# Score pieces of 128 queries by two heads, and an FFN worked by tile of 128 rows with its gates shut inside PSUM

## The diff under test

A score piece is now 128 queries of two heads (128 output partitions, two matmuls, one for each head) instead of 64 queries of four heads (four matmuls of 64 partitions). It has the tile shape of a load. On the diagonal it takes 256 or 512 keys, where it took 128, 256, 384 or 512, and the mask is three pairs of small bf16 products. GpSimd no longer masks any probabilities (`SHUT` is empty): the loads of those blocks are masked by TensorE like the rest. The FFN and what leads to it run tile by tile (128 rows). The gates stay in PSUM, and the experts that a row doesn't go to are shut by adding -1e25 there in bf16 products; the routing weight comes by one product and one copy (`even`, `w_out`). The PSUM pairs are now four single banks, of which a piece takes two. The second half's FFN tiles are worked in two pieces of 256 columns (`KS`). Both priority tables (`FIRST`, and a new one, `NUDGE`, for single tasks) hold new numbers, and the three added constants make the second constant transfer wider by 386 columns.

```diff
-SHUT = [(0, 1), (0, 2), (0, 3)]
+SHUT = []
+WIDE = (True, True)
...
-def piece_keys(n, j, a):
+def piece_keys(n, i, a):
 
     c = ORDER[n][0]
-    return (HK, False) if a < c else (P * (j + 1), True)
+    return (HK, False) if a < c else (P * (2 * (i // 2) + 2 if WIDE[c] else i + 1), True)
 
...
 def mode(name):
 
-    return {"piece": 1, "load": 2, "values": 3, "stack": 4, "q_stack": 4}.get(name[0], 0)
+    if name[0] == "piece":
+        return 2 if WIDE[ORDER[name[1]][0]] else 1
+    return {"load": 2, "values": 3, "stack": 4, "q_stack": 4, "masks": 5}.get(name[0], 0)
 
...
-                    ("pair", 1, ("max", n, j, a)), n - PIECE)
+                    ("pair", 2, ("max", n, i, a)), n - PIECE)
...
-STAY = 29.01
+STAY = -3.81
...
-        const_b = sb("const_b", [P, 3, P], BF16)
-        ident_b, pick, shade = const_b[:, 0, :], const_b[:, 1, :], const_b[:, 2, :]
+        const_b = sb("const_b", [P, 7, P], BF16)
+        ident_b, pick, shade, cover, late, other_b = (const_b[:, z, :] for z in (0, 1, 2, slice(3, 5), 5, 6))
+        never = sb("never", [P, 2], BF16)
...
                 pool.wait_ge(later_in, 16)
                 g.tensor_copy(const_b[:, 0, :], ident)
-                g.tensor_copy(const_b[:, 1:3, :].rearrange("p c t -> p (c t)"), later_f[:, 0:2 * P]).then_inc(const_set, 1)
+                g.tensor_copy(never[:], never_f)
+                g.tensor_copy(const_b[:, 3:6, :].rearrange("p c t -> p (c t)"), later_f[:, -2 - 3 * P:-2])
+                g.tensor_copy(const_b[:, 1:3, :].rearrange("p c t -> p (c t)"), later_f[:, 0:2 * P])
+                g.tensor_scalar(other_b, ident, OTHER, None, ALU.mult).then_inc(const_set, 1)
 
...
+                if WIDE[c]:
+                    of = low_top[:, n].rearrange("p (i r) -> p i r", r=2)
+                    rows = tops[:, b, :, 0:2, :]
+                    chain.link(g.tensor_copy(rows[:, :, :, ROWS], of))
+                    last = g.tensor_tensor(rows[:, :, :, ROWS + 1], of, rows[:, :, :, ROWS], ALU.subtract)
+                else:
...
+            def w_out(e):
+                _, c, t = e
+                in_ring(act, "even", c, t)
+                a_.activation(w_all[:, c, t, :], ps[:, ring("even", c, t), 0:P], ACT.Copy).then_inc(done["w_out"], 1)
...
+            def hits(e):
+
+                _, c, t = e
+                chain.link(v.scalar_tensor_tensor(hit[:, c, t, :], logit(c, t), best[:, c, t:t + 1], ramp[:, t, :],
+                                                  ALU.is_equal, ALU.mult))
+                chain.link(v.tensor_reduce(rank[:, c, t:t + 1], hit[:, c, t, :], AX.X, ALU.max))
+                v.tensor_scalar(out_of[:, c, t, :], ramp[:, t, :], rank[:, c, t:t + 1], 1.0, ALU.is_equal, ALU.subtract
+                                ).then_inc(done["hit"], 1)
...
+                _, c, t, k = e
+                after(dve, "masks", c, t)
+                after(dve, "w_out", c, t)
+                of = some(c, k)
+                g_ = ps[:, pair("gate", c, t), :].rearrange("p (z t) -> p z t", t=P)[:, of, :]
+                v.scalar_tensor_tensor(g_sb[:, c, t, of, :], g_, 0.5,
+                                       w_all[:, c, t, None, :].to_broadcast((P, PAIRS // KS[c], P)), ALU.mult, ALU.mult
                                        ).then_inc(done["feed"], 1)
...
+                if WIDE[c]:
+                    wide_piece(n, i, a, keys, diagonal)
+                    return
...
+            def wide_piece(n, i, a, keys, diagonal):
+
+                c, u = ORDER[n]
+                t, s = i // 2, i % 2
+                bank = pair("piece", n, i, a)
+                both = [(bank + r, slice(64 * r, 64 * r + 64)) for r in range(2)]
+                for b, rows in both:
+                    last = mm(ps[:, b, 0:keys], rows_q[rows, c, s, u, P * t:P * t + P], rows_k[rows, a, s, u, 0:keys],
+                              start=True, stop=not diagonal, skip_group_check=True)
+                if diagonal:
+                    for b, rows in both:
+                        mm(ps[:, b, keys - 2 * P:keys - P], cover[rows, 0, :], late[rows, :], start=False, stop=False,
+                           skip_group_check=True)
+                    for b, rows in both:
+                        mm(ps[:, b, keys - P:keys:Q], cover[rows, 0, :], never[rows, :], start=False, stop=False,
+                           skip_group_check=True)
+                    for b, rows in both:
+                        last = mm(ps[:, b, keys - P:keys], cover[rows, 1, :], late[rows, :], start=False, stop=True,
+                                  skip_group_check=True)
+                last.then_inc(done["piece"], 1)
...
+                    if WIDE[c]:
+                        for t in range(QT):
+                            at = s * HQ + t * P
+                            last = mm(ps[:, bank, at:at + P],
+                                      tops[:, n % TOPS, 2 * t + s, 0:2, :].rearrange("p r m -> p (r m)"), ident_b,
+                                      start=False, stop=(s, t) == (1, QT - 1), skip_group_check=True)
+                        continue
...
+            def even(e):
+
+                _, c, t = e
+                after(pe, "weight", c, t)
+                mm(ps[:, ring(*e), 0:P], weight[:, c, t:t + 1].to_broadcast((P, P)), ident, start=True, stop=True
+                   ).then_inc(ring_mm, 1)
...
+            def experts_mm(e):
+
+                _, c, t = e
+                after(pe, "h_t", c, t)
                 pe.wait_ge(expert_in, 16)
+                for z in range(PAIRS):
+                    last = mm(ps[:, pair(*e), z * P:(z + 1) * P], (w_g if e[0] == "gate" else w_u)[:, z * P:(z + 1) * P],
+                              h_t[:, c, t * P:(t + 1) * P], start=(z == 0), stop=e[0] == "up", skip_group_check=True)
+                last.then_inc(done[e[0]], 1)
...
             def masks(e):
 
-                c, k = e[1], int(e[0][-1])
-                pe.wait_ge(done["hw"], COUNT["hw", c])
-                for z in range(2):
-                    pr = 2 * k + z
-                    for t in range(QT):
-                        at = z * HQ + t * P
-                        for e_ in range(2):
-                            last = mm(ps[INNER * e_:INNER * (e_ + 1), pair("masks0", c) + k, at:at + P],
-                                      hw[:, c, t, 2 * pr + e_:2 * pr + e_ + 1].to_broadcast((P, INNER)), ident,
-                                      start=True, stop=True)
-                last.then_inc(done["masks1"] if k else pair_mm, 1)
-
...
+                _, c, t = e
+                after(pe, "hit", c, t)
+                pe.wait_ge(const_set, 1)
+                for z in range(PAIRS):
+                    for e_ in range(2):
+                        last = mm(ps[INNER * e_:INNER * (e_ + 1), pair("gate", c, t), z * P:(z + 1) * P],
+                                  out_of[:, c, t, 2 * z + e_:2 * z + e_ + 1].to_broadcast((P, INNER)), other_b,
+                                  start=False, stop=True, skip_group_check=True)
+                last.then_inc(done["masks"], 1)
```

More of the change, by code:

```diff
@@ L167, in add @@
     def add(name, engine, us, after, space=None, first=0.0):
-        out[name] = (engine, us, after, space, first + FIRST.get(group(name), 0.0))
+        out[name] = (engine, us, after, space, first + FIRST.get(group(name), 0.0) + NUDGE.get(name, 0.0))
     def act(columns):
@@ L183, in works @@
         add(("xn_t", c), "act", act(k), [("turn_x", c)], None, r)
[L184 removed]
+        add(("keys", c), "pe", 0.7 * n, [("xn_t", c)], ("pair", 2, ("rest_q", c)), r)
         add(("hi_k", c), "act", act(k) + 0.09, [("keys", c)], None, r)
@@ L245, in works @@
     for c in range(HALVES):
-        f = FFN[0] if LAST_OF[c] < UNITS - 1 else 0
         units = [n for n, unit in enumerate(ORDER) if unit[0] == c]
-        add(("weigh0", c), "pe", 0.72, [("gather", n) for n in (units[:-1] if LAST_OF[c] == UNITS - 1 else units)],
-            ("pair", 1, ("attn", c)), f)
-        add(("attn0", c), "dve", 0.6, [("weigh0", c)], None, f)
-        add(("weigh", c), "pe", 0.27, [("attn0", c), ("gather", units[-1])], None, f)
-        add(("attn", c), "dve", 0.45, [("weigh", c)], None, f)
@@ L274, in works @@
-        for k in range(2):
-            add(("feed", c, k), "dve", dve(512), [("g_out", c, k), ("masks%d" % k, c)]
-                + ([("feed", c, 0)] if k else []), None, f)
-            add(("bend", c, k), "act", act(512), [("feed", c, k)], None, f)
-            add(("fed", c, k), "dve", dve(512), [("feed", c, k), ("up%d" % k, c)]
-                + ([("fed", c, 0)] if k else []), None, f + 0.1)
-            add(("hidden", c, k), "dve", dve(512), [("bend", c, k), ("fed", c, k)], None, f + 0.2)
@@ L335, in plan @@
         if engine == "pe":
-            idle = at - engine_at["pe"] - 0.25
-            if idle > 0.4:
-                orders["pe"].append(("busy", int(idle / 0.107 * FILL), sum(
+            early = at < 16
+            idle = at - engine_at["pe"] - (0.1 if early else 0.25)
```

(184 more changed lines are left out.)

505 lines of the change are left out of this document (290 added, 215 removed).

## What the kernel has to compute

```python
def _layernorm(x, axis=-1, eps=1e-05):
    m = jnp.mean(x, axis=axis, keepdims=True)
    v = jnp.var(x, axis=axis, keepdims=True)
    return (x - m) / jnp.sqrt(v + eps)
...
    # attention: x is (4, 1024, 128), 16 heads of 8, float32
    scores = jnp.einsum('bhqd,bhkd->bhqk', q, k) / jnp.sqrt(jnp.float32(HEAD_DIM))
    scores = jnp.where(mask, scores, jnp.float32(NEG))        # causal
    attn = jax.nn.softmax(scores, axis=-1)
    out = jnp.einsum('bhqk,bhkd->bhqd', attn, v)
    return out @ Wo.T + bo
...
    # FFN: 8 experts of 64, each row goes to its best one
    logits = x @ gate_w.T
    top_v = jnp.max(logits, axis=-1)
    sel = jnp.argmax(logits, axis=-1)
    rw = jax.nn.sigmoid(top_v)
    for e in range(n_exp):
        mask = (sel == e).astype(x.dtype)
        xs = x * (rw * mask)[:, None]
        g = xs @ w_gate[e].T
        u = xs @ w_up[e].T
        out = out + u * jax.nn.silu(g) @ w_down[e].T
...
    x = x + _L0_attn_ref(_layernorm(x, axis=-1), ...)
    x = x + _L0_ffn_ref(_layernorm(x, axis=-1), ...)
```

## The kernel as it stood

| | us |
|---|---|
| median of 3 runs | 115.23 |
| lowest to highest | 115.0 to 116.89 |
| the profiled execution's own time | 115.28 |
| its span on the slowest core (all cores 112.3 to 113.2) | 113.2 |
| busy in the span: TensorE matmul / VectorE / ScalarE / GpSimd | 100.1 / 73.0 / 74.1 / 28.7 |

### One profiled run, no edit

How to read it: one execution, slowest core, us unless ns; L and a number is a source line. 1 busy time by engine, 2 the same in 40 slices (tenths; PEclk the granted TensorE clock), 3 DMA queues, 4 the chain that set the end, 5 groups by cost and what they waited for, 6 DMA issues and landing times.

```text
span 113.2 us, 3622 instructions; the slowest of 8 cores (112.3 to 113.2 us)
## 1 busy us (share of the span) xinstructions
PE 100.1 (88%) x1504; PEld 56.3 (50%) x1504; DVE 73.0 (64%) x141; ACT 74.1 (65%) x170; POOL 28.7 (25%) x77
## 2 busy tenths in 40 slices
PE   4986889777978999899999999999999979889981
PEld 3754666543543533443433433446374348787760
DVE  5538772599969997998795886623143014984762
ACT  0434767955559798799977987997897933414220
POOL 7466600000331859969002000110300000300000
PEclk9999999999999999999999999999999999999999
DMA  2757100440430000000000000000000000001001
GB/s 59 139 196 228 50 6 0 145 145 13 139 120 17 0 3 6 0 0 6 6 0 0 6 0 0 0 6 0 6 0 0 3 6 0 0 0 49 3 0 46
DMA packets 2920, 3.97 MB, mean 35 GB/s; under 512 B 280, under 2 KB 2456, under 8 KB 2904
## 3 DMA queue, kind: packets, MB, share of 16 engines
q1 hardware_dynamic: 2328, 3.10, 9.3%
q10 hardware_dynamic: 576, 0.64, 1.9%
HBM read 2.69 MB, written 1.05 MB: 33 GB/s over the span
## 4 chain that ended last, share of the span: by engine, by line
PE 66%; DVE 16%; ACT 5%; DMA 5%; issue 4%; POOL 1%; SPq 1%; DVEq 0%
PE ps L1132 18%; PE ps L1109 13%; PE ps L1071 9%; DVE low_top L834 6%; DMA x_sb<-x 5%; PE ps L1184 3%; PE ps L1026 3%; PE ps L1197 3%; PE ps L1210 3%; PE ps L1090 2%; PE ps L1147 2%; DVE hidden L934 2%; ACT prob L719 2%; PE ps L1094 2%; DVE hidden L942 1%
## 5 line engine op out<-in xcount | busy, mean ns | idle before, releaser
L719 ACT ACTIVATE prob<-ps 128x512 f32<-128x512 f32 (+3 forms) x96 | 42.3, 492 | 6.5 <-PE ps L1117 3.5
L831 DVE TENSOR_REDUCE top_p<-ps 128x2 f32<-128x1024 f32 (+3 forms) x32 | 31.5, 1021 | 6.2 <-PE ps L1071 3.8
L1132 PE MATMUL ps<-prob,v_all 128*9 128x256 f32 (+3 forms) x384 | 23.9, 328 | 0.0
L1109 PE MATMUL ps<-rows_m,rows_k 64*128 64x256 bf16 (+3 forms) x192 | 16.3, 246 | 1.4 <-ACT prob L719 1.1
L1071 PE MATMUL ps<-rows_k,rows_q 64*64 64x512 bf16 (+3 forms) x192 | 16.0, 344 | 1.0 <-DVE low_top L834 0.9
L834 DVE TENSOR_REDUCE low_top<-ps 128x2 f32<-128x256 f32 (+3 forms) x16 | 12.5, 820 | 2.3 <-PE ps L1080 2.3
L1109 PEld LDWEIGHTS ps<-rows_m,rows_k 64*128 64x128 bf16 x192 | 6.1, 94 | 15.1 <-ACT prob L719 10.6
L630 POOL TENSOR_TENSOR tops<-low_top,later_f 128x16 bf16<-128x16 f32 x8 | 2.1, 268 | 39.2 <-DVE low_top L834 19.2
L1071 PEld LDWEIGHTS ps<-rows_k,rows_q 64*64 64x64 bf16 x192 | 5.2, 103 | 9.8 <-issue 3.7
L1132 PEld LDWEIGHTS ps<-prob,v_all 128*9 128x9 f32 x384 | 6.0, 88 | 6.9 <-issue 3.2
L690 ACT ACTIVATE rows_k<-ps,early_f 128x512 bf16<-128x512 f32 (+1 forms) x10 | 5.9, 612 | 4.4 <-PE ps L1026 4.4
(11 more groups left out here) (97 smaller groups left out, 147.2 us busy)
## 6 DMA issues: line engine op xcount, KB each, us to landing
expert_f<-experts SPq DMA_DIRECT2D x1, 768.0 KB, 4.0
rows_k<-stacked_k SPq DMA_DIRECT2D x4, 192.0 KB
stacked_k<-part SPq DMA_DIRECT2D x1, 384.0 KB, 3.2
later_f<-later ACTq DMA_DIRECT2D x1, 366.5 KB, 6.2
stacked_k<-part SPq DMA_DIRECT2D x1, 256.0 KB, 2.9
out<-y SPq DMA_DIRECT2D x4, 64.0 KB, 1.7
early_f<-early SPq DMA_DIRECT2D x1, 209.5 KB, 4.7
x_sb<-x ACTq DMA_DIRECT2D x2, 64.0 KB, 3.7
```

Of the source, the lines that this page charges most:

```text
L719: a_.activation(prob[:, i % NB, 2 * r:2 * r + 2, 0:cols], ps[:, (PLACE["load", i] + r) % RING, 0:2 * cols].rearrange("p (s t) -> p s t", s ...
L831: v.tensor_reduce(top_p[:, n, :, j, a], ps[:, bank:bank + 2, 0:keys], AX.X, ALU.max).then_inc(done["max"], 1)
L1109: last = mm(ps[:, banks[r], s * cols:(s + 1) * cols], rows_k[rows, j // KB, s, u, k0:k0 + P], rows_m[rows, n, s * HQ + q0:(s + 1) * HQ], s ...
L1132: last = mm(ps[32 * g:32 * g + VCOLS, BANK_V, q0:q0 + cols], v_all[:, j, u * GH + g, :], prob[:, i % NB, g, 0:cols], start=(j == 0), stop= ...
```

## A guess before measuring

TensorE was taken to set the time from about 36 us to the end of attention, VectorE's score maxima before that. 115.2 - 3.7 + 0.2 + 0.7 = 112.4, another 0.6 off: 111.8 us, range 108.3 to 115.0.

## On the chip

The edit saved 3.0% of the run time.

The changed kernel took 111.67 us (median of 4 runs), against 115.15 us for the kernel before on the same chip: a ratio of 0.970, 95% interval 0.968 to 0.972. It is 3.5 us faster. The ratio leaves out one slow run of each kernel, 122.13 and 116.89 us. The profiled execution took 111.74 us, its slowest core had a span of 109.9 us at a granted clock of 1.00.

The account below looks back on a forecast made before the run.

Parts of the forecast that it names:

- the mask products in bf16: FFN masks on TensorE: four float32 groups of 16 records, 4.2 us in all, become 1.4 us in bf16, 2.8 us less.
- Score pieces: Attention's score pieces on TensorE: the loads' tile shape saves 3 us, wider diagonals cost 2.5 us back.
- the shared tile shape: Score pieces given the loads' shape: 0.07 us saved on most of the 48 pieces, 3 us in all.
- The diagonal pieces: 32 diagonal pieces with three mask products and 64 more keys on average add 0.08 us each, 2.5 us.
- VectorE's wider maxima: Diagonal score maxima grow 4.2 us; hidden after 36 us, but costing 0.7 us in the stage before.
- strongest risk: Mid-attention: VectorE's added 4.2 us bind, TensorE waits for late maxima; 4 us lost against the sum, 116 us.
- The FFN by tile with its orders: FFN worked by tile: 0.6 us of added fixed costs, 1.5 us less idle time at the end through overlapping engines.
- the moved masks: Moving 12 masks from GpSimd to TensorE adds 0.7 us.
- fixed costs: FFN work by tile adds about 0.6 us of fixed costs.
- idle time: At the end, FFN work by tile lets the engines overlap: 1.5 us less idle time.
- a better order: Masks out of the last half's chain and the first half's FFN done earlier: another 0.6 us off.

## Afterwards

### Why the prediction was right, and where its terms were not

The forecast was 111.8 us, from 108.3 to 115.0; the kernel took 111.67 against 115.15, a ratio of 0.970 (0.968 to 0.972). The direction and the size held. The main cause is the one that the forecast put first. Two other terms were wrong: the pieces came out 1.6 us better than forecast and the rest of the change 1.2 us worse. That they nearly cancelled, and the sum landed within 0.2 us, was luck.

**The main cause: the mask products in bf16, 2.7 of the 3.5 us.** In float32 each of four groups is 16 records and 0.95 to 1.09 us; in bf16 it is 8 records and 0.29 to 0.41 us (the smaller figures are halves of two groups in a row). With the changed kernel's masks put back to float32 in the same places it took 114.36 us, 2.7 slower, which is the sum of what the four groups grew by: 1.90 for 0.57 us at the end and 1.09 for 0.41 twice earlier. The forecast had 2.8. It holds because two of the groups stand where TensorE is busy nearly all the time, 61.51 of 63.00 us from the first load to the last sums, and the other two lie behind it on the chain that ends last, between gates and up products without a gap. The kernel before with bf16 masks alone took 112.95 us: three groups of the four were on its chain and gave 2.1 us. There the mask carried the routing weight, which bf16 then rounds. The changed kernel keeps the weight in float32 in products of its own, and these have a price that is counted below.

**Score pieces: forecast 0.5 us of gain for TensorE and 0.7 of loss for VectorE, together 0.2 slower; measured 1.4 us faster.** With the pieces made the old way and every order kept the kernel took 113.07 us. The saving by the shared tile shape was given as 0.07 us for most of 48 pieces. Laid side by side, the two traces show it in full only where no masks are added: 11 of 14 comparable pieces off the diagonal saved 0.11 to 0.13 us each (load to values 0.54 for 0.66), and all 14 together 1.37 us, about the whole 1.4. The diagonal pieces, with three mask products and some with a wider block, cost about what they saved: from 40 us on they came out 0.01 us dearer to 0.05 cheaper each; this part of the forecast was about right. So the term that was mis-sized is the saving of the shape, and VectorE's 0.7 us did not come. The Trainium skill, in "TensorEngine Tiling (Array Packing)", section "Key Properties", says that a change of tiling mode drains TensorE. The 0.32 us from a load to a piece of 64 output partitions, for 0.23 to one of the load's shape, agree with that. So does what happens after a product with the values, which has neither shape: there the pieces of both shapes start 0.34 us after its start (at 61.09 us in the changed kernel, 61.84 with the old pieces).

**VectorE's wider maxima: forecast 0.7 us in the first stage, and as the strongest risk 4 us.** The sizes were right (687 and 1221 ns in place of 421 and 952), and VectorE is busy 11.96 of 12 us between 24 and 36 us and 11.64 between 48 and 60. But with the maxima alone back at their old widths the kernel took 111.37 us: 4.2 us of vector work cost 0 to 0.3. The error was to take an engine that is busy almost throughout for the one that binds. VectorE itself stood idle for 5.7 us before its maxima of the second half, nearly all of it waiting for pieces, while TensorE waited only 0.6 us for these maxima; so VectorE had room, and from 72 to 80 us it was busy only 4.55 of 8 us, while TensorE had work to the end of attention at 94.

**The FFN by tile with its orders, the moved masks and the banks: forecast 0.8 us faster (0.6 of fixed costs, 1.5 of idle time saved, 0.7 for the moved masks, 0.6 off for a better order), measured 0.4 us slower.** That is the changed kernel with the old pieces and float32 masks put back: 115.83 against 115.41, ratio 1.004 (1.001 to 1.006). The idle time was saved nearly as forecast: behind the last sums TensorE's idle and dummy time fell from 4.6 us (21.10 less 16.99, and 0.49 of dummies) to 3.3. The moved masks cost what was forecast: a load's mask delays the next product by 0.06 us (56.22 to 56.28 in the changed kernel), 0.7 us for 12. The step that failed is the 0.6 us of fixed costs. The products that spread the routing weight over the partitions, which the kernel before did not have, alone take 0.42, 0.42 and 0.45 us of the chain, 1.3 us, and smaller vector operations come on top. These three terms, 1.3 saved and 0.7 and 1.3 spent, are read from the traces and give 0.7 us slower, near the 0.4 measured; no run takes them apart, and none shows the 0.6 us for a better order. Seen so, the bf16 masks and the float32 weight products that they need are worth about 1.4 us together in this kernel (2.7 less 1.3).

**In the changed kernel the first half's FFN has to stand inside attention.** With the first half's masks and up products held back to the end of attention, as the kernel before had them, the changed kernel took 116.01 us, 3 to 4 us more. All FFN tiles then meet on VectorE behind the last sums, and that stage grows from 15.8 to 20.6 us. The kernel before had its first half's masks and up products there too, with fewer and longer vector operations; whether priorities made for that place would regain some of the loss was not tried.

So 3.5 us are 2.7 for the masks and 1.4 for the pieces, less 0.4 to 0.6 for the rest. The two parts add: 0.023 and 0.012 of the ratio when undone singly, 0.034 together.

### What to carry to other kernels

Where TensorE has no idle time, count what a product costs it and change its type first: a mask of zeros and ones needs no float32, and in the changed kernel each group of 16 records made 8 gave its whole 0.7 us. Count also what makes the cheap type possible: here the routing weight had to leave the mask, and its own products cost 1.3 us. Before charging an engine's extra work to the time, see whether its results are waited for; a busy share of 97% did not mean that VectorE set the time here. Give small products the tile shape of their neighbours, and count the steps between shapes as well as the products.

### What the hardware showed

- A step from a 64x128 load to a piece of 64 output partitions took 0.09 us more than to one of 128 output partitions (0.32 for 0.23 us from start to start), though four quarter-array matmuls of 512 columns themselves take as long as two half-array ones (0.41 and 0.38 us).
- Two bf16 matmuls of only 2 columns still have records of 0.17 us, but delay what follows by about 0.03 us (55.27 to 55.30).
- A mask product (128 columns, 128 input and 64 output partitions, two of them side by side) has two records in float32 and costs about 0.13 us of TensorE (1.02 to 1.09 us for 16 records, 8 products); in bf16 it has one record and costs about 0.04 to 0.05. A float32 product of 128 output partitions cost nearly twice that, 0.24 us (1.89 us for the 16 records, 8 products, of the gates).
